# Four conditional layers over token pairs: y's fp32 products in two column halves of the array

## The diff under test

The two calls of y_part per pair become one call of y_parts. Each feature block's product is issued as two products of 64 feature columns of x_in; the first writes partitions 0 to 63 of the bank, the second partitions 64 to 127. All 128 rows of g are streamed in each. Waits, banks and the two signals per pair stay as they are.

```diff
-            def y_part(t, yh, ps):
-
-                if yh == 0:
-                    pe.wait_ge(x_ok, 16 * (t + 1))
-                    pe.wait_ge(g_ok, t + 1)
-                for k in range(4):
-                    n = P * (4 * yh + k)
-                    ins = mm(ps[:, P * k:P * k + P], x_in[:, n:n + P], g[:, :], start=True, stop=True)
-                ins.then_inc(y_done, 1)
+            def y_parts(t):
+
+                pe.wait_ge(x_ok, 16 * (t + 1))
+                pe.wait_ge(g_ok, t + 1)
+                for k in range(KT):
+                    ps = (r2, r1)[k // 4]
+                    for f in range(0, P, TOK):
+                        n = P * (k % 4)
+                        ins = mm(ps[f:f + TOK, n:n + P], x_in[:, P * k + f:P * k + f + TOK], g[:, :],
+                                 start=True, stop=True)
+                    if k % 4 == 3:
+                        ins.then_inc(y_done, 1)
...
             def iteration(t, fill):
-                y_part(t, 0, r2)
-                y_part(t, 1, r1)
+                y_parts(t)
...
-                    y_part(0, 0, r2)
-                    y_part(0, 1, r1)
+                    y_parts(0)
```

## The computation

```python
def reference(x, ...):
    x = x + L0(x, W, lora_A[labeler], lora_B_w)          # dense 1024x1024 plus a low-rank part
    x = x + einsum("bct,bcd->bdt", x, weights[condition]) # token mix, 64x64 per block
    x = x + L2(x, W, Wr, A, B)                           # dense plus gated experts (top 2 of 8)
    base = einsum("bsi,oi->bso", x, W3) + b
    diff = einsum("bsi,bio->bso", x, 2 * mask - 1)       # a 1024x1024 int mask per block
    return x + base + diff * coeff[:, None, None]
```

## Baseline

| what | value |
|---|---|
| median of 3 runs | 707.99 us (703.92 to 710.06) |
| profiled execution, its own time | 703.93 us |
| profiled execution, span | 702.1 us |
| granted TensorE clock over the span | 0.999 |
| PE busy | 692.4 us (99%) |
| PEld busy | 607.2 us (86%) |
| DVE busy | 455.5 us (65%) |
| ACT busy | 308.4 us (44%) |
| HBM traffic | 242 GB/s over the span |
| PE's share of the chain that ended last | 95% |

### One profiled run, no edit

One profiled execution on the slowest core, in us unless ns is written; L12 is line 12 of the kernel. 1 busy time (PEld: TensorE's weight loads), 2 busy tenths in 40 slices (PEclk: granted clock), 3 DMA queues, 4 the chain that ended last, 5 costly groups with the idle time before them and its releaser, 6 DMA issues.

```text
span 702.1 us, 11676 instructions
## 1 busy us (share of the span) xinstructions
PE 692.4 (99%) x3574; PEld 607.2 (86%) x3574; DVE 455.5 (65%) x1072; ACT 308.4 (44%) x574; POOL 16.7 (2%) x25
## 2 busy tenths in 40 slices
PE   8999999999999999999999999999999999999997
PEld 8999999788888888888888888888888888888876
DVE  5621214777667766777686867676767676767657
ACT  5411214544444443545453535353636363535353
POOL 4100002100000000000000000000000000000000
PEclk9999999999999999999999999999999999999999
DMA  9400156577777787878787778787878787878893
GB/s 333 138 34 30 61 150 212 196 255 269 266 270 266 269 276 258 279 256 274 263 279 261 277 233 306 241 301 233 294 247 285 261 282 264 276 264 284 269 367 118
DMA packets 89519, 170.24 MB, mean 242 GB/s; under 512 B 9762, under 2 KB 14754, under 8 KB 89506
## 3 DMA queue, kind: packets, MB, share of 16 engines
q1 hardware_dynamic: 89218, 169.68, 71.5%
q10 hardware_dynamic: 288, 0.40, 0.3%
HBM read 161.66 MB, written 8.39 MB: 242 GB/s over the span
## 4 chain that ended last, share of the span: by engine, by line
PE 95%; DVE 2%; DMA 2%; issue 0%; ACT 0%; POOL 0%; DVEq 0%; POOLq 0%
PE d_base L970 23%; PE c L943 23%; PE d_m L977 15%; PE r L866 7%; PE r L920 7%; PE c L866 5%; PE r L909 4%; PE c L959 3%; PE d_base L866 2%; DMA mask_in<-in_mask 1%; PE c L957 1%; PE c L970 1%; PE r L977 1%; PE r L954 1%; DMA m_raw<-in_w 1%; DVE last_out L834 0%
## 5 line engine op out<-in xcount | busy, mean ns | idle before, releaser
L943 PE MATMUL c<-pv_hi,yt 128*128 128x448 f32 (+1 forms) x512 | 183.8, 387 | 0.0
L970 PE MATMUL d_base<-q_hi,x3t 128*128 128x512 f32 (+1 forms) x488 | 176.7, 393 | 0.0
L479 ACT ACTIVATE sign<-mask_in 128x1024 fp32r<-128x1024 int32 x124 | 129.1, 1055 | 72.9 <-DMA mask_in<-in_mask 72.7
L977 PE MATMUL d_m<-sign,x3t 128*128 128x512 f32 x480 | 141.7, 391 | 0.0
L498 ACT ACTIVATE x_raw<-x3b 32x128 f32<-32x128 f32 x248 | 76.1, 307 | 86.2 <-DVE x3b L671 43.9
L943 PEld LDWEIGHTS c<-pv_hi,yt 128*128 128x128 f32 x512 | 96.2, 188 | 19.4
L970 PEld LDWEIGHTS d_base<-q_hi,x3t 128*128 128x128 f32 x488 | 91.5, 188 | 18.3
L977 PEld LDWEIGHTS d_m<-sign,x3t 128*128 128x128 f32 x480 | 90.1, 188 | 18.1
L642 DVE TENSOR_SCALAR sign<-mask_in 128x1024 fp32r<-128x1024 int32 x124 | 84.2, 691 | 29.5 <-DMA mask_in<-in_mask 27.6
L943 PE MATMUL c<-pv_lo,yt 128*128 128x512 f32 (+1 forms) x256 | 97.3, 380 | 0.0
L970 PE MATMUL d_base<-q_lo,x3t 128*128 128x512 f32 (+1 forms) x244 | 95.5, 391 | 0.0
(11 more groups left out here) (143 smaller groups left out, 794.6 us busy)
## 6 DMA issues: line engine op xcount, KB each, us to landing
mask_in<-in_mask SPq DMA_DIRECT2D x248, 512.0 KB, 5.8
x_in<-in_x SPq DMA_DIRECT2D x16, 512.0 KB, 4.2
out_x<-out_sb SPq DMA_DIRECT2D x30, 256.0 KB, 3.8
q_raw<-in_w3t SPq DMA_DIRECT2D x8, 512.0 KB, 5.9
last_mask<-in_mask SPq DMA_DIRECT2D x8, 512.0 KB, 8.5
m_raw<-in_m2ext SPq DMA_DIRECT2D x7, 580.0 KB, 9.2
a_raw<-in_labelers SPq DMA_DIRECT2D x30, 128.0 KB, 2.7
m_raw<-in_w SPq DMA_DIRECT2D x6, 512.0 KB, 3.2
```

The lines of the kernel that those rows point to most:

```text
L479: nc.scalar.activation(sign[:, s % RING, :, :], mask_in[:, s % RING, :, :], ACT.Copy, scale=2.0, bias=-1.0).then_inc(sign_odd, 1)
L943: ins = mm(c_ps[h][:, 0:n_cols], yt[:, k, a, :], b[:, k, cols], start=(k == 0 and n == 0), stop=False)
L970: ins = mm(ps, x3t_of(k, end, slice(a, a + 2)), b[:, k, cols], start=(k == 0 and n == 0), stop=(k == KT - 1 and n == 2))
L977: ins = mm(ps[:, :], x3t_of(k, end, slice(2 * b, 2 * b + 2)), signs[:, b, :], start=(k == 0), stop=(k == KT - 1))
```

## Expected

TensorE was taken to bound the kernel, with the stream setting y's pace: no gain from overlapping halves, plus about 0.4 us a pair for entering and leaving the split, 708 + 6 = 714 us, between 702 and 738.

## Measured

New time over old: 1.0086, so slower.

| what | before | after |
|---|---|---|
| median of 11 runs each, us | 705.32 | 712.60 |
| lowest to highest, us | 703.81 to 710.06 | 709.89 to 715.75 |
| profiled execution, its own time / span, us | 703.93 / 702.1 | 711.01 / 709.2 |
| PEld busy, us | 607.2 | 605.6 |
| y's stationary loads, records | 256 of 128 columns | 512 of 64 columns |

The ratio of after to before is 1.0086, 95% interval 1.0061 to 1.011: slower by 0.9%, about 6 us; the two medians differ by 7.3 us. Forecast were 714 us and 6 us more.

The account below looks back on a forecast made before the run.

Parts of the forecast that it names:

- the two halves would run at the same time and win nothing: In y: 32 records of 106 ns a pair fill 16 slots, 1.70 us again, so no gain.
- the stream, not the weight load, sets y's pace: In y: streaming all of g, not loading weights, was taken to set the 106 ns a record.
- the rival that would have made the kernel faster: In y: weight load is the bound and halves, up to 13.6 us saved, about 695 us; over 1% faster given 0.11.
- the end would move by what y costs: In the loop over pairs: TensorE has no gaps, so y's longer or shorter time moves the end almost one for one.
- entering and leaving the split costs about 0.4 us a pair: Around y: two bubbles plus a half record cost about 0.4 us a pair, 6 us in all.
- two bubbles of 0.1 to 0.2 us: At entry into and exit from the split y: estimated pauses of 0.1 to 0.2 us a pair.
- a half record at the end: At y's end: an extra half record a pair, counted within the about 0.4 us.
- the 0.32 us by which the first product behind y is followed: Behind y, before the change: 0.32 us instead of 0.23, taken as a sign that entering and leaving the split costs something.
- The slower side: In y: halves overlap not at all or partly; without overlap 3.4 us a pair, 735 us; over 1% slower given 0.44.

## Review

### Why the prediction was right, and in what it was off

**That the two halves would run at the same time and win nothing.** This held. y is 32 matmul records a pair after, 16 before; from its first start to the next product's it takes 1.90 us against 1.70, of which 0.17 is the late start of that next product, and two records add 0.11 us, as one did before. The Trainium skill, TensorEngine Tiling (Array Packing), section Key Properties, has it that tiles load and multiply independently; the trace agrees, with 512 records in 31.5 us of busy time against 256 in 31.1.

**That the stream, not the weight load, sets y's pace.** The prediction left the load as the rival that would have made the kernel faster, about 695 us. With all products split but all of one half of the array issued ahead of the other within each bank, the first records run alone, with half the weight columns each, and still start 0.11 us apart, like the full ones, although two of their loads can begin 0.06 us apart (two full ones: 0.11). Halving the load buys nothing here. That the stream is what remains is an inference: no run changed the number of streamed columns.

**That the end would move by what y costs, and that entering and leaving the split costs about 0.4 us a pair.** This is the main cause of the measured 0.9%: at each change between whole-array and split products TensorE waits, and it doesn't load weights ahead across it. Before, y's first load began 0.20 us ahead of its first matmul, hidden under the product in front. After, load and matmul begin together, at the entry with 0.30 us of idle time in the weight loads and at the exit with 0.17, ended by no semaphore. The Trainium skill, TensorEngine Tiling (Array Packing), section Key Properties, says that changing the tiling mode drains TensorE; the trace agrees, as the first record behind a switch starts only 0.07 us before the modelled end of the record in front, at entry and exit alike. A pair's stretch around y grew by 0.31 us and the iteration by 0.33, from 36.03 to 36.36 us, 5.3 us over 16 pairs, of the 6 us by the ratio or 7.3 by the medians.

That it is the switch, and not the number of instructions, was shown by moving the one without the other. With only one of y's eight products split, the ratio of the time to before was 1.0081 against the change's 1.0086. With every second product split, four entries and exits a pair, it was 1.0323 and the stretch grew by 1.36 us, 0.34 for each entry and exit. In the kernel with one split product about 0.19 us of the 0.34 are waiting at the two switches and 0.15 the two weight loads that nothing hides.

**Where it was off.** The term for the switches was 0.4 us a pair and measured 0.31 to 0.33. Its two bubbles of 0.1 to 0.2 us came out: about 0.14 on entering (y starts 0.09 later, and its first records are 0.05 longer) and 0.19 on leaving. Its third part, "a half record at the end", doesn't exist: the two halves start and end within 0.01 us of each other. And the bubbles were judged by another sign, the 0.32 us by which the first product behind y is followed; that delay was there before and grew by 0.02 only, while the product's own start came 0.17 us later. So their size was an estimate without a row on a switch, and that it fits is in part luck. The total of 714 us was also counted from 708, the median of three runs; over 11 runs the kernel before has 705.32, so the same 6 us would have given about 711, and the median measured was 712.6. That 714 lies so near owes something to the high base.

**The slower side, that the halves don't overlap (735 us).** It didn't come true. Even with the order that works against overlap, in each bank the four products of one half ahead of the four of the other, y took 2.50 us, so the halves overlapped in part, and the kernel 719.26 us.

### What to carry to other kernels

Splitting by columns a product that already filled the array won nothing here: both halves stream the whole moving operand, at the same time, so the pace stayed where it was, and an entry into split products with its exit cost 0.31 to 0.34 us. If a kernel does need split products, gather them into one run, since one split product cost as much as eight, and let the halves alternate, since one half ahead of the other took 2.50 us for y instead of 1.90. Look for such a switch where the weight loads pause with no semaphore behind it. Before crediting a smaller weight load, find out whether something beside it takes as long: here a record took 0.11 us whether its load took 0.11 or 0.06.

### What the runs showed of the hardware

- Records in different halves of the array start together: the second of two lengthened the stretch by 0.01 us, and 32 records took 1.90 us.
- A switch costs at both ends. In the change y's start came 0.09 us later on entering, and the stretch from there to the product behind y became 0.20 us longer. At each switch the first load and its matmul begin together, 0.07 us before the modelled end of the record in front.
- With all of one half issued ahead of the other in each bank, 32 records took 2.50 us and not the 3.4 us of 32 times 0.106. By its pace TensorE starts records of the other half before records that stand ahead of them in the program, and the record that signals the first bank's end, 16th in the program, was the 19th to start. The Trainium skill, TensorE: Matmul & The Clock Gate, section The mechanism, says that matmuls start and end strictly in program order; here the measured order (19th instead of 16th) and pace (16 records in 1.15 us) speak against that for starts in different halves, and the measurement decides.
